# Attention with a learned distance bias: the lead-in before the first scores in a new order and new column blocks

**Profiler page.** How to read it: one execution, slowest core, us unless ns; L and a number is a source line. 1 busy time by engine, 2 the same in 40 slices (tenths; PEclk the granted TensorE clock), 3 DMA queues, 4 the chain that set the end, 5 groups by cost and what they waited for, 6 DMA issues and landing times.

```text
span 175.7 us, 3092 instructions; the slowest of 8 cores (170.2 to 175.7 us)
## 1 busy us (share of the span) xinstructions
PE 150.0 (85%) x924; PEld 107.0 (61%) x924; DVE 124.0 (71%) x318; ACT 106.1 (60%) x252; POOL 87.1 (50%) x149
## 2 busy tenths in 40 slices
PE   5264977429999999989998999999999999999970
PEld 4162665326889877727675564766565767678850
DVE  2386089999998866778779877776678576411973
ACT  3529779000247848899979999597879778130000
POOL 8426189992527863754986935042151352202311
PEclk9999999965999999999999999999999999999997
DMA  1995981800000004303257028805040000000041
GB/s 1 242 252 162 278 214 31 283 11 0 0 0 0 0 13 146 116 12 78 73 167 225 0 47 230 268 0 149 0 143 10 0 2 4 2 0 2 4 174 64
DMA packets 11459, 14.95 MB, mean 85 GB/s; under 512 B 4273, under 2 KB 5106, under 8 KB 11442
## 3 DMA queue, kind: packets, MB, share of 16 engines
q1 hardware_dynamic: 11442, 14.74, 29.3%
HBM read 12.73 MB, written 1.09 MB: 79 GB/s over the span
## 4 chain that ended last, share of the span: by engine, by line
PE 55%; DVE 16%; DMA 8%; ACT 7%; issue 5%; SPq 4%; POOL 3%; DVEq 0%; POOLq 0%; ACTq 0%
PE ps_o L755 10%; PE ps_pt L730 9%; DMA ks_row<-L_cond_k_scale 8%; PE ps_g L674 7%; PE ps_s L770 7%; PE ps_g L770 7%; DVE wq_lo L454 4%; PE ps_s L720 4%; PE ps_s L721 3%; ACT pr L976 3%; PE ps_pt L740 2%; DVE wo_lo L450 2%; DVE xt_lo L1352 2%; ACT qa L950 2%; PE ps_o L674 2%
## 5 line engine op out<-in xcount | busy, mean ns | idle before, releaser
L1444 DVE CUSTOM_DVE_ANT_0 pr<-ps_s,tb,nsn 128x512 f32<-128x512 f32 (+1 forms) x64 | 32.9, 545 | 14.2 <-PE ps_s L721 13.7
L976 ACT ACTIVATE pr<-pr,mn 128x512 f32<-128x512 f32 (+1 forms) x64 | 35.1, 551 | 1.0 <-DVE mn L1444 0.8
L730 PE MATMUL ps_pt<-ident,pr 128*128 128x128 f32 x160 | 23.0, 275 | 0.5 <-ACT rb L996 0.3
L730 PEld LDWEIGHTS ps_pt<-ident,pr 128*128 128x128 f32 x160 | 18.1, 141 | 5.8 <-ACT pr L976 2.6
L755 PE MATMUL ps_o<-pts,v 128*64 128x512 f32 (+3 forms) x128 | 21.2, 446 | 0.2
L720 PE MATMUL ps_s<-ka,qa 128*128 128x512 f16 (+1 forms) x64 | 18.9, 302 | 1.5 <-DVE mn L1444 1.5
L1459 DVE COPY pts<-ps_pt 128x512 f32<-128x512 f32 x23 | 15.8, 687 | 5.4 <-PE ps_pt L730 3.0
L721 PE MATMUL ps_s<-kb,qb 65*128 65x512 f16 (+1 forms) x64 | 18.2, 300 | 0.0
L1104 POOL TENSOR_TENSOR rq<-qssg,half 128x8 f32<-128x8 f32 x8 | 14.0, 1750 | 6.3 <-DVE qssg L1378 6.2
L936 ACT ACTIVATE qsq<-ps_g 128x512 f32<-128x512 f32 x6 | 3.6, 593 | 17.2 <-PE ps_g L674 17.2
L1163 POOL TENSOR_TENSOR den<-rs,pn 128x4 f32<-128x4 f32 x16 | 3.3, 209 | 21.2 <-ACT pn L982 16.1
(11 more groups left out here) (261 smaller groups left out, 394.7 us busy)
## 6 DMA issues: line engine op xcount, KB each, us to landing
tb<-bias_rows SPq DMA_DIRECT2D x8, 512.0 KB, 4.1
xs<-x SPq DMA_DIRECT2D x8, 256.0 KB, 5.0
qa<-L_cond_Wq SPq DMA_DIRECT2D x4, 512.0 KB, 14.9
xs<-L_cond_Wout SPq DMA_DIRECT2D x4, 512.0 KB, 4.5
pr<-L_cond_w SPq DMA_DIRECT2D x2, 512.0 KB, 8.1
qb<-qa SPq DMA_DIRECT2D x7, 128.0 KB, 2.2
out<-xs SPq DMA_DIRECT2D x3, 256.0 KB, 2.1
tb<-L_cond_b SPq DMA_DIRECT2D x1, 256.0 KB, 6.7
```

The lines of the kernel that those rows point to most:

```text
L730: mm = pe.transpose(ps_pt[n % 2][:, col + (t - b) * P:col + (t - b + 1) * P], pr[:, slot(p, h), S_AT[t] + (t - b) * P:S_AT[t] + (t - b + 1 ...
L976: act.activation(e, e, ACT.Exp, bias=mn[:, s, t:t + 1], scale=-1.0, accum_out=rs[:, s, t:t + 1]).then_inc(exp_done, 1)
L1444: dve.tensor_tensor_reduce(pr[:, s, S_AT[t]:S_AT[t] + S_N[t]], ps_s[i % SBANKS][:, 0:S_N[t]], tb[p % 2][:, h, 0:S_N[t]], 1.0, nsn[:, t, 2 ...
```

**Timings so far.**

| | before |
|---|---|
| median (range) | 175.95 us (174.56 to 176.81) |
| profiled execution | 177.19 us; span of its slowest core 175.7 us |
| PE busy | 150.0 us (85%) |
| VectorE (DVE) busy | 124.0 us (71%) |
| ScalarE (ACT) busy | 106.1 us (60%) |
| GpSimd (POOL) busy | 87.1 us (50%) |
| first and last scores on PE | 74.8 us, 145.6 us |
| DMA | 14.95 MB, 11459 packets |

**Computes.**

```
xn = ln(x, g_norm)                               # x: 512 x 512 on each core
q  = l2norm(xn @ Wq) * q_scale                   # 16 heads of 64
k, v = split(xn @ Wkv)                           # one head of 64, shared by all q heads
k  = l2norm(k) * k_scale ; plus one null key and value (cond)
h  = silu(ln(pos @ w0 + b0, g0))                 # the distance network, 512 distances
h  = silu(ln(h @ w1 + b1, g1))                   # 512 x 512 @ 512 x 512
bias = (h @ w2 + b2)[i - j]                      # 16 values per distance
attn = softmax(8 * q k^T + [null_bias, bias], causal, mask)
out  = x + ln((attn @ v) @ Wout, g_out)
```

**Change tried.**

- The DMAs of x are issued first, then Wq in three column blocks (heads 0 to 3, 4 to 9, 10 to 15), Wkv between the halves of the first. The vectors w0, b0, g0 and g_norm come as rows of 128 on ScalarE's queue and are turned by one PE transpose.
- x is only centred before it is turned; its root goes into V afterwards, and the l2 norms of q and k drop it (the guard is scaled by the variance).
- `first_q` projects K, V and four heads together (384 columns) into four banks, k by k. Block 1 has 6 heads and the null scores' 16 columns, block 2 has 6 heads: 12 q tiles instead of 8. `keys_values` and its own squares, sums and roots go.
- b1 is added in PSUM by a matmul of two rows (its high and low part), instead of a VectorE add per tile. The warm-up matmuls go.
- The whole SCHEDULE is ordered anew.

```diff
-    warm_up:0 small_constants:0 line_net:0 fill:0 sums_net:0 mean_net:0 centre_net:0 ...
+    small_constants:0 fill:0 stats_x:0 turn_vectors:0 take_vectors:0 sign_row:0 mean_x:0 sums_net:0 shift_x:0 stats_x:1 mean_net:0
+    centre_x:0 centre_net:0 line_net:0 turn_x:0 moments_by_part:0 mean_x:1 stats_x:2 line_net:1 shift_x:1 null_key:0 mean_x:2
...
+    root_net:0 first_q:0 hi_x:2 lo_x:1 hi_x:3 null_key_weights:0 lo_x:2 hi_wq:1 lo_x:3 line_net:2 turn_roots:0 place_mask:0
+    first_q:1 hi_w1:0 scale_net:0 lo_wq:1@gpsimd null_weights:0 hi_hidden:0 silu_net:0 lo_w1:0@gpsimd first_q:2 scale_net:1
+    line_net:3 scale_net:2 hi_hidden:1 scale_net:3 hi_b1:0 first_q:3 lo_hidden:0@vector silu_net:1 guard_x:0 root_x:0 lo_b1:0
...
-WARM_UPS = (4, 4)
-LEAD_Q = 6
+LEAD_Q = 10
+BLOCKS = 3
+HEAD0 = [0, 4, 10, 16]
+WIDTH = [2 * DH + 4 * DH, 6 * DH + H, 6 * DH]
...
-            for i, src in enumerate((w0[0, :], b0, g0)):
-                sp.dma_start(net_col[:, i, :], src.rearrange("(k p) -> p k", p=P), ...)
             for t in range(T):
                 sp.dma_start(xs[:, t, :], x[0, t * P:(t + 1) * P, :]).then_inc(x_in[t], 16)
+            load_wq(0, 0)
+            sp.dma_start(wkv_in[:], Wkv.rearrange("(k p) n -> p k n", p=P)).then_inc(wkv_loaded, 16)
+            load_wq(0, 1)
...
+            def first_q(k):
+                banks = [bank_of("q", t)[0] for t in range(T)]
+                pe.wait_ge(wkv_ready, 1)
+                pe.wait_ge(wq_ready[0], k // 2 + 1)
+                pe.wait_ge(xt_hi_made, k + 1)
+                for w in (wq_hi, wq_lo):
+                    for t in range(T):
+                        pe.matmul(banks[t][:, 0:WIDTH[0]], xt_hi[:, k, t * P:(t + 1) * P], w[0][:, k, :], start=k == 0 and w is wq_hi, stop=False)
+                pe.wait_ge(xt_ready, k + 1)
+                for t in range(T):
+                    mm = pe.matmul(banks[t][:, 0:WIDTH[0]], xt_lo[:, k, t * P:(t + 1) * P], wq_hi[0][:, k, :], start=False, stop=k == KC - 1)
+            def hidden_bias():
+                for m in range(T):
+                    pe.matmul(net_banks[m][:], ones2[:], b1_hl[:], start=True, stop=False)
...
-                act.activation(xs[:, t, :], xs[:, t, :], ACT.Identity, scale=rstd[:, t:t + 1], bias=shift[:, t:t + 1])
+                act.activation(xs[:, t, :], xs[:, t, :], ACT.Identity, bias=shift[:, t:t + 1]).then_inc(xn_ready, 1)
...
-                dve.tensor_tensor(z[:, m, :], net_banks[m][:], row_b1, ALU.add).then_inc(z_sum, 1)
```

More of the change, by code:

```diff
@@ L19 @@
 PAIRS = H // 2
-CH = 2
-HC = H // CH
-KV = H + 2 * DH
+BLOCKS = 3
+HEAD0 = [0, 4, 10, 16]
+WIDTH = [2 * DH + 4 * DH, 6 * DH + H, 6 * DH]
+Q_AT = [DH, 0, 0]
+V_AT = DH + 4 * DH
+NULL_AT = 6 * DH
+HMAX = 6
 SCALE = 8.0
@@ new lines @@
+    square_q:7 sum_q:6 scale_q:5 root_q:6 turn_q:4 scores:0 hi_q:5 sum_q:7 scores:1 null_scores:1 scores:2 drain_q:4 lo_q:5@vector
+    root_q:7 scale_q:6 hi_q:6 turn_q:5 project_q:8 scale_q:7 null_scores:2 hi_q:7 null_scores:3 lo_q:6@vector null_scores:4
+    drain_q:5 lo_q:7@vector null_scores:5 turn_q:6 add_bias:0 turn_q:7 lo_wo:1@gpsimd drain_q:6 project_q:9 add_bias:1 square_q:8
+    add_bias:2 drain_q:7 sum_q:8 scores:3 null_scores:6 scores:4 square_q:9 add_bias:3 scores:5 null_scores:7 exponent:0 add_bias:4
@@ new lines @@
+    scores:6 root_q:8 exponent:1 add_bias:5 scores:7 exponent:2 sum_q:9 exponent:3 null_scores:8 exponent:4 add_bias:6 root_q:9
+    exponent:5 add_bias:7 scores:8 scale_q:8 exponent:6 scores:9 scores:10 exponent:7 turn:0 null_scores:9 scale_q:9 hi_q:8
+    null_distance:0 hi_q:9 turn:1 null_distance:1 drain:0@vector denominator:0 null_exponent:0 lo_q:8@vector drain:1@scalar turn:2
+    denominator:1 add_bias:8 turn_q:8 drain:2@scalar turn:3 drain_q:8 lo_q:9@vector turn:4 scores:11 drain:3@vector turn_q:9
@@ new lines @@
+    null_exponent:1 pv:0 drain_q:9 add_bias:9 add_bias:10 pv:1 null_values:0 exponent:8 scores:12 invert:0 invert:1 add_bias:11
+    spread:0 scores:13 exponent:9 add_bias:12 scores:14 spread:1 project_q:10 exponent:10 add_bias:13 exponent:11
+    first_null_values:0 add_bias:14 square_q:10 drain:4@vector scores:15 scores:16 add_bias:15 exponent:12 sum_q:10 scores:17
+    scores:18 exponent:13 project_q:11 add_bias:16 root_q:10 exponent:14 exponent:15 add_bias:17 exponent:16 null_scores:10
+    add_bias:18 scores:19 exponent:17 scores:20 null_distance:2 add_bias:19 null_distance:3 scores:21 hi_wo:2 lo_wo:2@gpsimd
@@ new lines @@
+    add_bias:20 scores:22 turn:5 turn:6 add_bias:21 drain:5 scores:23 pv:2 add_bias:22 drain:6@scalar turn:7 add_bias:23 exponent:18
+    scores:24 scale_out:0 exponent:19 turn:8 exponent:20 denominator:2 drain:7@vector scores:25 scores:26 null_exponent:2
+    drain:8@vector null_exponent:3 turn:9 square_q:11 denominator:3 null_distance:4 invert:2 exponent:21 invert:3 null_distance:5
+    turn:10 sum_q:11 spread:2 pv:3 null_exponent:4 exponent:22 drain:9@vector root_q:11 null_exponent:5 exponent:23 add_bias:24 pv:4
@@ new lines @@
+    turn:11 hi_wo:3 spread:3 add_bias:25 exponent:24 denominator:4 add_bias:26 denominator:5 scores:27 scores:28 exponent:25
+    drain:10@vector hi_out:0 add_bias:27 turn:12 drain:11 add_bias:28 null_distance:6 scores:29 lo_out:0@gpsimd exponent:26
+    scores:30 add_bias:29 exponent:27 scores:31 turn:13 exponent:28 pv:5 lo_wo:3@gpsimd add_bias:30 exponent:29 add_bias:31
+    scores:32 drain:12@vector exponent:30 scores:33 drain:14@scalar drain:13@vector turn:14 null_distance:7 invert:4 invert:5
@@ new lines @@
+    denominator:6 turn:15 scale_out:1 null_exponent:6 scale_q:10 exponent:31 pv:6 spread:4 null_exponent:7 hi_out:1 scale_q:11
+    spread:5 hi_q:10 scores:34 turn:16 drain:15@vector hi_q:11 null_scores:11 drain:17 lo_q:10@vector denominator:7 turn:17 invert:6
+    invert:7 turn_q:10 lo_q:11@vector drain:16@vector drain_q:10 turn_q:11 pv:7 lo_out:1@vector drain_q:11 null_values:1 add_bias:32
+    pv:8 turn:18 turn:19 exponent:32 add_bias:33 out:0 add_bias:34 drain:18@scalar out:1 add_null_values:0 exponent:33 scores:35
@@ new lines @@
+    scores:36 drain:19@vector hi_nvw:0 scores:37 out:8 add_bias:35 exponent:34 add_bias:36 turn:20 null_distance:8 exponent:35
+    spread:6 turn:21 drain:20@scalar scale_out:2 scores:38 spread:7 scores:39 out:9 drain:21@vector hi_out:2 pv:9 add_bias:37
+    exponent:36 add_bias:38 pv:10 exponent:37 turn:22 add_bias:39 exponent:38 scores:40 drain:22@vector null_distance:9
+    null_exponent:8 scores:41 lo_out:2@gpsimd null_exponent:9 scores:42 exponent:39 turn:23 add_bias:40 drain:23 turn:24 pv:11
@@ new lines @@
+    denominator:8 add_bias:41 denominator:9 drain:24@scalar spread:8 turn:25 invert:8 invert:9 add_bias:42 exponent:40 turn:26
+    drain:25@vector scores:43 spread:9 exponent:41 scores:44 scores:45 add_bias:43 exponent:42 turn:27 add_bias:44 null_distance:10
+    exponent:43 scores:46 out:2 drain:26@scalar add_bias:45 exponent:44 scores:47 out:10 add_bias:46 exponent:45 turn:28 add_bias:47
+    drain:27@scalar scores:48 scale_out:3 null_distance:11 denominator:10 scores:49 exponent:46 scores:50 add_bias:48 pv:12
@@ new lines @@
+    exponent:47 null_exponent:10 null_exponent:11 add_bias:49 hi_out:3 denominator:11 pv:13 turn:29 add_bias:50 drain:28@scalar
+    scores:51 scores:52 add_bias:51 drain:29 scores:53 turn:30 add_bias:52 null_distance:12 exponent:48 lo_out:3@gpsimd turn:31
+    drain:30@vector scores:54 exponent:49 scores:55 pv:14 drain:31@vector exponent:50 turn:32 null_exponent:12 add_bias:53
+    exponent:51 turn:33 drain:32@scalar denominator:12 out:11 add_bias:54 exponent:52 add_bias:55 turn:34 scale_out:4 scores:56
@@ new lines @@
+    exponent:53 null_distance:13 spread:10 scores:57 exponent:54 invert:10 invert:11 scores:58 add_bias:56 pv:15 drain:33@scalar
+    spread:11 hi_out:4 add_bias:57 pv:16 spread:12 scores:59 out:3 exponent:55 invert:12 add_bias:58 null_exponent:13 exponent:56
+    scores:60 add_bias:59 turn:35 drain:34@scalar add_bias:60 null_distance:14 denominator:13 scores:61 spread:13 scores:62
+    exponent:57 turn:36 add_bias:61 drain:35 scores:63 pv:17 add_bias:62 exponent:58 turn:37 add_bias:63 exponent:59 out:16
@@ L133, with uses_of @@
-ALL_USES = [(use, i) for name, i, _ in SCHEDULE for use in USES.get(name, ()) if use != "qt" or i >= T]
-MAIN_USES = [u for u in ALL_USES if u[0] == "nv" or u[0] == "q" and u[1] >= LEAD_Q or u[0] == "qt"]
+LEAD_Q = 10
+def uses_of(name, i):
+    if name == "turn_k":
+        return [("ka", 0), ("kb", 0)]
+    if name == "first_q":
+        return [("q", t) for t in range(T)] if i == 0 else []
+    return [(use, i) for use, item in USES.items() if item == name]
+ALL_USES = [u for name, i, _ in SCHEDULE for u in uses_of(name, i)]
@@ L135 @@
+MAIN_USES = [u for u in ALL_USES if u[0] == "nv" or u[0] in ("q", "qt") and u[1] >= LEAD_Q]
 LEAD_USES = [u for u in ALL_USES if u not in MAIN_USES]
@@ L145, in g_use, with block_of @@
     return next((b, g_uses(b).index((name, i))) for b in range(GBANKS) if (name, i) in g_uses(b))
```

(150 more changed lines are left out.)

452 lines of the change are left out of this document (202 added, 250 removed).

**Predicted.** The prediction took PE's useful work plus idle time to set the end, with room in the first 42 us: 175.95 - 7 (lead) - 1.5 (projections) + 1 (b1) + 1 (q tiles) = 169.4, say 169 us, range 163 to 176.

**After the run.** Slower: a run takes 6.7% more time than it did.

The changed kernel is slower: 187.34 us median (186.57 to 188.56, 4 runs) against 176.38 us (174.56 to 177.90, 4 runs) for the kernel before on the same chip. The ratio is 1.0665 with a 95% interval of 1.0553 to 1.0776. In some executions the cores of one die, sometimes of both, run at a lower granted clock and the time is longer, or it lies over 1.5% above the fastest of its kernel; ratios, and the medians of the runs further down, leave these executions out (without the one of 177.90 us the median before is 175.95 us). The profiled execution's slowest core spans 186.7 us, against 175.7.

A forecast was written before the change was run, and what follows sets the result against it.

The forecast's parts named there:

- x is turned at 10 us and the first projection starts at 15 us: In the lead: x turned at about 10 us, first projections at about 15 us, x being loaded first and centred without a root.
- About 15 us without useful PE work instead of 22: In the first 42 us: PE time carrying nothing falls from about 22 us to about 15, which gives 7 us.
- Some 4 us of waits for low parts: In the lead, after the first projections start: PE waits some 4 us for low parts, within the 15 us without useful work.
- PE as full behind the lead as it had been: From 42 to 160 us: PE idle for only 2.4 of 118 us, so the room is ahead of that.
- the strongest way to end slower: GpSimd and VectorE slow each other, bias table no earlier, four extra q tiles lengthen the crowded stage by 4 us: 180 us.
- PE's work hardly changes: Projection products on PE: 28.2 us before, 26.7 after; four products with b1 give 1 us back.
- Four more q tiles: allow 1 us: Extra ScalarE, VectorE and GpSimd steps of four more q tiles, more of them beside the scores, cost 1 us.

**Why the prediction was wrong.**

The prediction was 169 us (163 to 176), faster; the kernel took 187.34, slower by 6.6%.

**The main cause.** The new list makes VectorE, which executes it in order, wait in the lead for late rows and for GpSimd, and it moves q tiles into a stage that was full. The kernel lost 5.1 us up to the point where VectorE first adds the bias to scores (72.3 to 77.4 us, medians of the cores) and 5.5 us from there to the end (100.2 to 105.7). For the first part, runs showed two separate losses. With the null key and the mask put later in the list the kernel took 181.8 us; with four of GpSimd's five products for the null key cut to one column, 181.63 us; with both, 176.5 us, the time of the kernel before. In that last run the first addition is 4.6 us earlier than before the change, and the stage behind it, 5.0 us longer, takes it back. The second part is shown as a stretch of the trace, and only in part explained.

**"x is turned at 10 us and the first projection starts at 15 us."** This step failed first. The projection started at 26.2 us. I read in the old chain that the k_scale row takes 13.7 us to land and counted the wait among what the change relieves; I never looked where the new list puts the item that needs it. It stands ahead of the means and shifts of the last two x tiles, and VectorE waited 10.0 us there, with every engine idle from 12 to 18 us. In the old list the wait for the row was 5.2 us long and PE had the network's product meanwhile. With that item put later the projection did start at 15.5 us, and yet no gain could be told from the noise (186.4 us): the mask row, landing at 29.5 us, stopped VectorE for 10.0 us at the next place. Only with both moved did 5.5 us come.

**"About 15 us without useful PE work instead of 22."** The term from which the 7 us of gain came. In the first 42 us PE was without work for 20.3 us (42 - 21.7), so the lead gave 1.6 us and not 7. The 15 was not added up either: a first projection at 15 us and 4 us of waits make 19, less PE's work for the network before it, which had no term.

**"Some 4 us of waits for low parts", and PE as full behind the lead as it had been.** Wrong in size and place. Between 42 and 160 us PE was idle for 11.9 us instead of 2.4, 8.3 of them between 48 and 60 us, where the kernel before kept it busy for 11.9 of 12 us. VectorE was busy for 11.5 of those 12 us. Low parts, and the guards (the floor under the squares before their root), take 0.2 to 0.7 us alone and took up to 2.3 beside a long GpSimd operation, and the rest of VectorE's list came late behind them. GpSimd's key products are not new, but the last of them began at 48.5 us instead of 37.7, in the middle of this work. Block 1 of the projections can't fill the hole, because its columns hold the null scores, which need these products and the sums over them; the old kernel had q tiles without such a tie to run there. This was named as the strongest way to end slower, at 180 us, with a chance of 0.09 for any slower end. Both of its parts were there and larger than priced: the bias table came 8.0 us later (60.0 to 68.0) where it was to come no earlier, and the stage behind grew by 5.5 us instead of 4.

The Trainium skill, "SBUF — State Buffer", section "SBUF: two separate sides", states that GpSimd and a VectorE operation with two SBUF inputs or in a 2-port mode take a shared port pair as an exclusive lock for the whole instruction, so that the other "fully blocks". The trace agrees: a five-column guard began at 40.86 us and took 1.84 instead of 0.23 us, ending 0.03 us after GpSimd's product of 40.82 to 42.67 us.

**"PE's work hardly changes."** Right: 150.0 us busy before, 149.0 after.

**"Four more q tiles: allow 1 us."** Mis-sized: from the first addition to the end it is 5.5 us more. On the slowest cores PE's busy time there rose by 4.8 us (92.6 to 97.4), VectorE's by 3.5 (69.4 to 72.9), ScalarE's by 0.7, and GpSimd's fell. Three tiles of 6 heads were projected behind the first addition where one tile of 8 heads had been: 36 matmuls of 384 columns, 6.2 us, for 12 of 512 columns, 2.85 us. Leaving out some 4.7 us of those matmuls gave back 1.5 us of the stage, and putting the list's tail in the old order moved 5 us from the last stretch into the one before it without changing the sum (105.7 us). So it is neither these matmuls alone nor the order of the tail. What the other steps of the extra tiles cost and what the order around the first additions costs was not separated.

**The clock.** The forecast had no price for a pause of PE. In the changed kernel PE was busy for 1.9 us from 48 to 53 us; then its granted clock fell to 0.50 (the 1.2 GHz level) and stayed there until past 63 us. The tile of q in that time took 4.1 us for 12 matmuls, the next one 2.2. Behind the first addition the clock was never lowered up to 160 us in the kernel before, on any core. In the changed kernel it was at 0.50 for 3.4 us on seven cores and for 6.8 us on one, within 15 us of that addition. Seven cores in the other runs had no such stretch, with all the work in place behind the first addition. On these it was 103.9 to 104.7 us to the end, 0.8 to 1.6 us less than the median of those cores of the same run that had 3.4 us of it. So about 1 us of the 5.5 is the clock. Ahead of the first addition no run isolates its cost.

**What to carry to other kernels.**

When a list that several engines walk in order is rebuilt, take every item that waits for a transfer and compare its place with the landing time in the trace. Do it for all of them: the longest wait hides the next, and removing one alone here gave nothing that can be told from noise. Work moved out of a lead has to be priced in the stage that takes it: 4.6 us of earlier start were worth nothing, because the full stage behind it grew by 5.0. And a low part or guard given to VectorE costs its own time plus what is left of GpSimd's operation beside it.

**What the runs showed of the hardware.**

First, not every VectorE operation is held by GpSimd. In the changed kernel a sum over 768 columns with one SBUF input took 0.95 us in the middle of GpSimd's low part of Wq (46.71 to 48.54 us), and 0.94 at 56.23 us with GpSimd idle. The five-column guard beside a key product, also with a single tensor from SBUF, was held for 1.84 us. First GpSimd, then VectorE:

```profile
40.82 1.85 POOL L1244 TENSOR_TENSOR rrw<-qa,nk_row 128x768 f32<-128x768 f32 x1
...
46.71 1.83 POOL L506 TENSOR_TENSOR wq_lo<-qa,wq_hi 128x768 fp32r<-128x768 f32 x1
```
```profile
40.86 1.84 DVE L1504 TENSOR_SCALAR qssg<-qss,guard 128x5 f32<-128x5 f32 x1
...
47.17 0.95 DVE L1482 TENSOR_REDUCE wn_in<-rrw 128x12 f32<-128x768 f32 x1
...
56.23 0.94 DVE L1482 TENSOR_REDUCE wn_in<-pr 128x12 f32<-128x768 f32 x1
```

Second, the record of the granted clock and the pace of the matmuls can differ. After the idle stretch of the changed kernel the 384-column products followed each other at 0.32 us from 26.2 to 29.9 us and at 0.17 us from 30.5 us on, though the granted clock stood at 1.00 throughout. The pace, not only the clock column, has to be read.
